# Moving the pass for the maxima behind a round's first value product in an attention block kernel

**Profiler page.** How to read it: one execution, slowest core, us unless ns; L and a number is a source line. 1 busy time by engine, 2 the same in 40 slices (tenths; PEclk the granted TensorE clock), 3 DMA queues, 4 the chain that set the end, 5 groups by cost and what they waited for, 6 DMA issues and landing times.

```text
span 3362.8 us, 86283 instructions
## 1 busy us (share of the span) xinstructions
PE 3314.4 (99%) x37040; PEld 1775.3 (53%) x37040; DVE 2627.5 (78%) x2290; ACT 2455.4 (73%) x2766; POOL 1506.7 (45%) x1009
## 2 busy tenths in 40 slices
PE   7999999999999999999999999999999999999998
PEld 2455555555555555555555555555555555555554
DVE  6878778787787877878787787877878778787775
ACT  3777777777777777777777777777777777777776
POOL 0533636345363544635435354353534536345452
PEclk9999999999999999999999999999999999999999
DMA  3123232241321323313223222223223232241221
GB/s 123 39 55 89 64 89 63 53 108 49 86 76 44 108 60 74 86 47 90 64 73 83 70 74 61 78 75 87 58 59 94 63 86 64 52 111 48 59 81 47
DMA packets 250366, 242.87 MB, mean 72 GB/s; under 512 B 159360, under 2 KB 159360, under 8 KB 249984
## 3 DMA queue, kind: packets, MB, share of 16 engines
q1 hardware_dynamic: 249984, 237.36, 27.7%
HBM read 69.22 MB, written 33.55 MB: 31 GB/s over the span
## 4 chain that ended last, share of the span: by engine, by line
PE 97%; DVE 1%; ACT 1%; issue 1%; POOL 0%; DMA 0%; SPq 0%; DVEq 0%; POOLq 0%; ACTq 0%
PE sc L946 13%; PE sc L947 13%; PE proj L853 13%; PE proj L855 13%; PE proj L854 13%; PE o_acc L962 9%; PE side L925 8%; PE o_acc L970 7%; PE o_acc L964 7%; ACT p L519 1%; PE sc L853 1%; PE sc L854 1%; PE sc L855 1%; DVE max_all L663 0%; PE side L931 0%
## 5 line engine op out<-in xcount | busy, mean ns | idle before, releaser
L519 ACT ACTIVATE p<-sc 128x1024 f32<-128x1024 f32 x1024 | 1048.0, 1023 | 806.6 <-PE sc L947 794.3
L386 POOL TENSOR_TENSOR pl<-p,ph 128x1024 f16<-128x1024 f32 x252 | 539.0, 2139 | 1561.9 <-ACT ph L526 1412.4
L663 DVE TENSOR_REDUCE max_all<-side 128x2 f32<-128x2048 f32 x512 | 1169.8, 2285 | 43.7 <-PE side L925 40.9
L526 ACT ACTIVATE ph<-p 128x1024 f16<-128x1024 f32 x1024 | 1082.4, 1057 | 24.5
L680 DVE TENSOR_TENSOR pl<-p,ph 128x1024 f16<-128x1024 f32 x772 | 1024.4, 1327 | 19.7 <-ACT ph L526 19.7
L946 PE MATMUL sc<-q_cross,k_cross 128*128 128x512 f16 x2048 | 777.4, 380 | 15.4 <-ACT p L519 13.8
L947 PE MATMUL sc<-q_main,k_main 65*128 65x512 f16 x2048 | 779.3, 381 | 0.0
L962 PEld LDWEIGHTS o_acc<-vh,ph 128*128 128x128 f16 x8192 | 542.9, 98 | 277.0 <-issue 211.6
L962 PE MATMUL o_acc<-vh,ph 128*128 128x65 f16 x8192 | 634.0, 194 | 0.5 <-ACT ph L526 0.5
L964 PE MATMUL o_acc<-vl,ph 128*128 128x64 f16 x8192 | 628.5, 193 | 0.0
L964 PEld LDWEIGHTS o_acc<-vl,ph 128*128 128x128 f16 x8192 | 531.1, 98 | 62.6
(11 more groups left out here) (130 smaller groups left out, 3358.6 us busy)
## 6 DMA issues: line engine op xcount, KB each, us to landing
x_sb<-x SPq DMA_DIRECT2D x64, 512.0 KB, 5.8
stage<-x SPq DMA_DIRECT2D x120, 256.0 KB, 5.1
y<-stage SPq DMA_DIRECT2D x120, 256.0 KB, 2.0
q_cross<-nat_h SPq DMA_DIRECT2D x128, 128.0 KB, 2.3
q_cross<-nat_l SPq DMA_DIRECT2D x128, 128.0 KB, 2.3
k_cross<-nat_l SPq DMA_DIRECT2D x128, 128.0 KB, 2.4
k_cross<-nat_h SPq DMA_DIRECT2D x128, 128.0 KB, 2.3
q_main<-nat_h SPq DMA_DIRECT2D x128, 128.0 KB, 2.4
```

Source lines behind the costliest of these rows:

```text
L519: nc.scalar.activation(p32[:, s % 2, :, :], sc[:, :, :], ACT.Exp, scale=1.0 / MS).then_inc(exp_done, 1)
L526: nc.scalar.activation(ph[:, s % RING, :, :], p32[:, s % 2, :, :], ACT.Copy).then_inc(ph_done, 1)
L663: nc.vector.tensor_reduce(max_all[:, :, n], side[:, :, :, :].rearrange("p h k t -> p h (k t)"), axis=AX.X, op=ALU.max).then_inc(max_reduce ...
```

**Starting point.**

| what | before |
|---|---|
| median of three runs | 3364.99 us |
| the profiled execution's own time | 3364.95 us |
| its span | 3362.8 us |
| TensorE (PE) busy | 3314.4 us, 99% |
| VectorE (DVE) busy | 2627.5 us, 78% |
| ScalarE (ACT) busy | 2455.4 us, 73% |
| GpSimd (POOL) busy | 1506.7 us, 45% |
| granted TensorE clock, mean | 0.999 of full speed |
| coarse scores (L925), matmuls | 2048, busy 310.8 us |
| maxima (L663), reductions | 512, mean 2285 ns |

**Reference program.**

```python
xn = group_norm(x.reshape(16, 512, 1024), gamma, beta)           # 32 groups, eps 1e-5
qkv = jnp.einsum('oc,bct->bot', w_qkv, xn) + b_qkv[None, :, None]
q, k, v = jnp.split(qkv, 3, axis=1)                              # q and k scaled by 64 ** -0.25
w = jnp.einsum('bct,bcs->bts', q, k)                             # per head
w = jax.nn.softmax(w, axis=-1)
h = jnp.einsum('bts,bcs->bct', w, v).reshape(16, 512, 1024)
y = xn + jnp.einsum('oc,bct->bot', w_proj, h) + b_proj[None, :, None]
```

**Patch.** Within a round of TensorE's program, the first value product of the round (`weigh`) goes ahead of the coarse scores (`max_pass`) and of the waits in front of these. The other engines' programs are the same.

```diff
                 for r in range(KT):
                     score(b, p, 2 * r, start)
+                    if r > 0:
+                        weigh(b, p, 2 * r - 2, vpar)
+                    elif not start:
+                        weigh(before[0], before[1], STEPS - 2, before[2])
                     if p == 1 and r == 0 and not last:
                         pe.wait_ge(var_eps_done, b + 2)
                     if r < KT - 1 and has_next:
                         max_pass(g + 1, p + 1, r + 1)
                     if norm and r == KT - 1:
                         pe.wait_ge(gmean_copied, b + 2)
                     if r == KT - 1 and has_second:
                         max_pass(g + 2, p, 0)
-                    if r > 0:
-                        weigh(b, p, 2 * r - 2, vpar)
-                    elif not start:
-                        weigh(before[0], before[1], STEPS - 2, before[2])
                     tile(b, p, r, 0, first, last)
                     score(b, p, 2 * r + 1, start)
```

**After the run.** New time over old: 1.0013, so close to no change.

The kernel became slower by a little: the ratio of the times is 1.0013, with a 95% interval of 1.0007 to 1.0019.

The account below looks back on a forecast made before the run. The prediction took TensorE, busy for 99% of the span, to bound the kernel. Unchanged work and switch costs summed to 0 us in each of some 505 rounds, giving 3364 us, with a range of 3351 to 3379 us.

Parts of the forecast that it names:

- TensorE bounds the kernel, so moved work that stays the same size costs nothing.: Whole kernel: TensorE busy 99% of the span; the change pays only by shortening TensorE's own work or opening a wait.
- Switching to 64-row matmuls and back costs the same in the new place.: Each TensorE round: still two switches, about 0.09 us into 64-row matmuls and some 0.1 us back, neither cheaper nor dearer.
- VectorE starts its reduction later by a value product, and its idle time takes that up.: VectorE, each round: coarse scores end 0.73 us later, the reduction slips by up to that, and no new wait follows.
- The sum is 0 us in each of some 505 rounds.: TensorE, all rounds: with the same work and switches at unchanged cost, the change adds 0 us a round.
- The margin of 1.2 us: Round shown: low numerators end at 1602.71 us, and TensorE's value product wants them near 1603.9 us.
- The strongest way to a slower end: late low numerators hold up exponentials and scores.: Where VectorE has more to do: 0.4 us in each of 60 phases, about 3389 us; slower by over 0.2% had 0.21.

**Why the prediction was right in the middle and wrong at the ends.**

The main cause of the slower time: in the few rounds in which TensorE has no half projection tile to do, VectorE's reduction of the coarse scores (the maxima over them) is part of the chain that sets the pace, and the new order starts it later. That made the first image's first phase 1.5 us and the last image's third phase 1.6 us longer, shown by the new order in those rounds alone: 48.45 and 38.55 us, against 46.92 and 36.93 us at the same granted clock. With the new order everywhere but there, both kept their old lengths (46.99 and 36.94 us), and the time was 3365.09 us beside 3365.06 us of the kernel before. For the last image a test bears the cause out: with half of the reduction's work left out there, the new order cost 0.41 us and not 1.62 us. For the first image the place is shown, and the cause is read from the waits.

- *TensorE bounds the kernel, so moved work that stays the same size costs nothing.* Right for the 60 phases of the middle, which took 3092.82 us against 3092.40 us, with TensorE busy throughout.
- *Switching to 64-row matmuls and back costs the same in the new place.* Right: from the last score matmul to the first of the tile a middle round took 1.57 us, against 1.58 us. The Trainium skill, page "TensorEngine Tiling (Array Packing)", section "Key Properties", says that a change of tiling mode drains the engine. The trace agrees in that a switch costs time, and the same in either place: the coarse scores start 0.31 us after a 512-column matmul, where the next one of a run starts after 0.22 us, and behind eight narrow matmuls they start 0.34 us after the first of these, where a tile starts after 0.25 us. Either way the switch costs some 0.09 us.
- *VectorE starts its reduction later by a value product, and its idle time takes that up.* The first half was right: its waits for coarse scores went from 40.9 to 196.8 us, and in one middle round the wait grew by 0.72 us, from 0.72 to 1.44 us. In the middle the idle time did take it up.
- *The sum is 0 us in each of some 505 rounds.* This is the step that failed. By the program the change reaches 502 rounds, and 15 of them have no half tile. The margin of 1.2 us was read in one middle round of 6.5 us and carried to all rounds. In the last image's third phase a round without a tile takes 4.4 to 4.9 us in the kernel before; there ScalarE was busy for 33.71 of 36.93 us, and exponentials were already waiting for low numerators (0.6 us). With no margin to start from, the slip went through: those waits grew to 2.2 us. Taking half of the reduction away in that phase brought the cost of the new order down from 1.62 to 0.41 us, and to nothing in seven of its eight rounds.
- *The strongest way to a slower end: late low numerators hold up exponentials and scores.* The mechanism was the right one, the place was not. It was priced at 0.4 us in each of 60 phases with more work for VectorE; it came as 1.5 and 1.6 us in two phases with less work for TensorE. The round to look at was the one with the least work on the bounding engine, not the one with the most on the other.

The view of TensorE's waits in the kernel before had shown where to look. The prediction called these waits small and named those for exponentials and for low numerators. A row that it left out has TensorE wait for the reduction itself:

```profile
PE side L931 <- DVE max_all L663: 4.1, 3, 1.8
```

These three waits, in front of turning the maxima (L931), stand in the first two phases of the first image (1.5 and 1.8 us) and in the third of the last (0.8 us): the three phases that have both coarse scores and rounds without a tile.

The first image's first phase, the last image's third and the 60 phases of the middle together are 1.5 + 1.6 + 0.4 = 3.5 us of the 3.9 us between the medians. That sum is an upper one, as the first image's second phase, which also has rounds without a tile, may give some of it back. With 3.4 us of half clock it showed neither loss nor gain: 48.81 us, against 48.77 us. At full clock it took 47.27 us with the new order, in two executions, and 48.02 us with the old one, in a single one. Whether the order makes these 0.75 us, or the transfer of the maxima that the next scores waited for in that one execution (0.9 us), stays open.

In the profiled execution one more us lies in the first phase, which had half clock for 6.83 us and not 3.41: it took 49.42 us, where the same order with 3.4 us of half clock took 48.43 us. The old order had such a long stretch in one execution as well, and took 48.23 us with it; so at that clock, too, the new order is slower, by 1.2 us. Whether it brings the long stretches more often stays open, though the runs lean that way: the mean granted clock of an execution was 0.998, which in the traces went with some 10 us of half clock, in 13 of 22 executions of the two kernels that had the new order in the first image's rounds without a tile and not in the middle, against 17 of 55 executions beside them with the old order in these rounds.

**What to carry to other kernels.**

A busy share of 99% hides the stretches in which the bounding engine is not the bound, and a short wait in a view of totals can be all of the time that counts in one of them. Before an order is called free, its margin is to be read in the leanest round of each kind, at the start and the end of the program too, not only in the middle. And where an order is changed for the whole program, a test on the kind of round can keep the old one where another engine sets the pace.

**What the runs showed of the hardware.**

Half clock had its own price in these traces, beside the order of the program, and not the same one each time. With the old order, the first phase took 46.54 us with none, 46.92 us with 3.4 us of it and 48.23 us with 6.8 us; the second phase took 48.02, 48.77 and 50.08 us. So the first 3.4 us cost 0.4 to 0.8 us, and the next 3.4 us cost 1.3 us. It fell in the two first phases, where TensorE waits for other engines part of the time; in the 60 phases of the middle the granted clock was 1.00. The Trainium skill, page "TensorE: Matmul & The Clock Gate", section "Part 1: The HAM clock gate", says that the engine is throttled by default and that activity releases it. The trace agrees in that TensorE had been idle for 3.7 of 13.05 us before the clock fell in the kernel after, and busy for 6.80 of 6.83 us before it rose. But an execution with the old order had the same stretch idle for 2.8 of 13.05 us, and its clock did not fall. How long the half clock lasted varied from one execution to the next with the same program, so differences of 1 to 3 us can't be read from single times, but from the lengths of stretches at the same clock.
